# Half of a short last chunk left out on VectorE and TensorE, and VectorE's first blocks in its loop

### What does this kernel compute?

```python
q, k, v = xn @ wq + bq, xn @ wk + bk, xn @ wv + bv       # (n, H, DH), H = 8, 8, 4
scores = einsum('ehd,ehd->eh', q[dst], k[src]) * scale   # third layer: k[src] + 0.2 * rel[type]
m = segment_max(scores, dst)
ex = exp(scores - m[dst])
z = segment_sum(ex, dst)
agg = segment_sum((ex / z[dst])[:, :, None] * v[src], dst)
h = h + agg @ wo + bo
h = h + gelu(layernorm(h) @ w1 + b1) @ w2 + b2           # first two layers
```

### What was edited?

A block's number of whole chunks is read from its packed word. A last chunk with one or two slots is worked on in its first half alone, by VectorE (relation, product, head sums, weighting) and by TensorE (two matmuls instead of four). GpSimd now leaves out slots only from the fourth chunk on, and fetches the second and the third whole. VectorE's loop runs over all 49 blocks, where the first three and, in the third layer, the last one were written out; the parts of the older blocks stand behind a branch on the block's number.

```diff
+PARTIAL_FROM = 3
+HALF = CH // 2
+            def whole_chunks(self):
+                self.eng.reg_alu(self.whole, self.eng.snap((self.slots() + (CH - HALF - 1)) // CH), 1, ALU.max)
+                return self.eng.snap(self.whole, min_val=1, max_val=CPS)
...
+            def by_depth(eng, b, deep, part):
+                if isinstance(b, int):
+                    part(b)
+                    return
+                with eng.If(b >= DEPTH):
+                    part(deep)
+                    eng.nop()
+                with eng.Else():
+                    pick(eng, b, part, range(DEPTH))
+                    eng.nop()
...
                             with pool.If(slots_left > c * CH):
                                 free(c)
-                                with pool.If(slots_left >= (c + 1) * CH):
+                                if c < PARTIAL_FROM:
                                     gather(c, CH)
...
+                        def either(is_whole, do):
+                            if isinstance(is_whole, bool):
+                                do(CH)
+                                return
+                            with dve.If(is_whole):
+                                do(CH)
+                                dve.nop()
+                            with dve.Else():
+                                do(HALF)
+                                dve.nop()
                         def next_chunk(c):
                             if c:
-                                landed(c, slots)
+                                landed(c, slots if c >= PARTIAL_FROM else None)
+                            of_c = True if c == 0 or whole is None else whole > c
                             if typed:
                                 if c:
                                     products(c - 1)
-                                add_relation(c)
+                                either(of_c, lambda n: add_relation(c, n))
                             else:
-                                products(c)
+                                either(of_c, lambda n: products(c, n))
                             if c:
                                 head_sums(c - 1)
...
+                        either(True if whole is None else whole >= filled, end)
...
+                        with dve.Fori(0, filled if whole is None else whole) as c:
+                            chunk(c)
+                        if whole is not None:
+                            with dve.If(filled > whole):
+                                chunk(filled - 1, HALF)
+                                dve.nop()
                         dve.nop()
...
                             maxima(last, b, k, chunk0, filled)
...
+                        by_depth(dve, b, deep, older)
...
                             weight_sums(b)
                             even_out(b, k)
...
+                        by_depth(dve, b, deep, scales_of_older)
                         if exists(b):
-                            weigh(k, chunk0, filled)
+                            weigh(k, chunk0, filled, whole_chunks)
...
-                    iterate(dve, iteration)
+                    iterate(dve, iteration, 0, NB)
...
+                        with pe.Fori(0, filled if whole is None else whole) as c:
+                            chunk(c)
+                        if whole is not None:
+                            with pe.If(filled > whole):
+                                chunk(filled - 1, HALF)
+                                pe.nop()
+                            pe.nop()
```

More of the change, by code:

```diff
@@ L394, in __init__ @@
                 self.rounds = eng.alloc_register()
+                self.whole = eng.alloc_register()
                 eng.reg_mov(self.chunks, 0)
@@ L1296, in gather_round @@
                                 free(c)
-                                with pool.If(slots_left >= (c + 1) * CH):
+                                if c < PARTIAL_FROM:
                                     gather(c, CH)
[L1299 to L1302, removed]
+                                else:
+                                    with pool.If(slots_left >= (c + 1) * CH):
+                                        gather(c, CH)
+                                        pool.nop()
+                                    with pool.Else():
+                                        some(c)
+                                        pool.nop()
                                 pool.nop()
@@ L1343, in landed, with scores @@
                         dve.sem_inc(s["taken"], 1)
-                    def scores(b, k, chunk0, filled, meanwhile=lambda: None, slots=None):
+                    def scores(b, k, chunk0, filled, meanwhile=lambda: None, slots=None, whole=None):
                         q = ps_query.unsqueeze(1).broadcast_to([P, CH, D])
@@ L1358, in product, with by_heads, add_relation @@
                                 "p (s d) -> p s d", d=D)
-                        def add_relation(c):
-                            at = chunk_of(k, c, 0).rearrange("p s (h d) -> p s h d", h=H)
+                        def by_heads(ap, n):
+                            return ap[:, 0:n].rearrange("p s (h d) -> p s h d", h=H)
+                        def add_relation(c, n=CH):
                             if c >= 2:
@@ L1364, in add_relation, with products @@
                             nc.vector.tensor_tensor(
-                                product(c).rearrange("p s (h d) -> p s h d", h=H), at, rel_of(k, c).unsqueeze(2).broadcast_to([P, CH, H, DH]),
+                                by_heads(product(c), n), by_heads(chunk_of(k, c, 0), n),
+                                rel_of(k, c)[:, 0:n].unsqueeze(2).broadcast_to([P, n, H, DH]),
                                 ALU.add).then_inc(s["relk"], 1)
-                        def products(c):
+                        def products(c, n=CH):
                             if typed:
@@ L1373, in products, with head_sums @@
                                 dve.wait_ge(s["score"], chunk0 + c - 1)
-                            nc.vector.tensor_tensor(product(c), at, q, ALU.mult).then_inc(s["mul"], 1)
-                        def head_sums(c):
+                            nc.vector.tensor_tensor(product(c)[:, 0:n], at[:, 0:n], q[:, 0:n],
+                                                    ALU.mult).then_inc(s["mul"], 1)
+                        def head_sums(c, n=CH):
                             dve.wait_ge(s["mul"], chunk0 + c + 1)
@@ L1379, in head_sums @@
                             nc.vector.tensor_reduce(
[L1380 to L1383, removed]
+                                scw[:, slice(c * CH * H, c * CH * H + n * H) if isinstance(c, int) else
+                                    bass.ds(c * (CH * H), n * H)].rearrange("p (s h) -> p s h", h=H),
+                                by_heads(product(c), n), AX_X, ALU.add).then_inc(s["score"], 1)
+                        def either(is_whole, do):
[8 more added lines that the diff above has]
+                                dve.nop()
                         def next_chunk(c):
                             if c:
-                                landed(c, slots)
+                                landed(c, slots if c >= PARTIAL_FROM else None)
+                            of_c = True if c == 0 or whole is None else whole > c
                             if typed:
@@ L1411, in scores, with end @@
                                 settle(dve)
-                        if typed:
-                            products(filled - 1)
-                        head_sums(filled - 1)
+                        def end(n):
+                            if typed:
+                                products(filled - 1, n)
+                            head_sums(filled - 1, n)
+                        either(True if whole is None else whole >= filled, end)
                     def rel_of(k, c):
@@ L1472, in even_out, with weigh, chunk @@
                         scale_sums()
[L1474 to L1479, removed]
-                                                    ALU.mult).then_inc(s["weighted"], 1)
+                    def weigh(k, chunk0, filled, whole=None):
+                        def chunk(c, n=CH):
+                            at = chunk_of(k, c, 1)[:, 0:n].rearrange("p s (h d) -> p s h d", h=H)
+                            wt = exw[:, bass.ds(c * (CH * H), n * H)].rearrange("p (s h) -> p s h", h=H)
+                            nc.vector.tensor_tensor(at, at, wt.unsqueeze(3).broadcast_to([P, n, H, DH]),
+                                                    ALU.mult).then_inc(s["weighted"], 1)
+                        with dve.Fori(0, filled if whole is None else whole) as c:
[4 more added lines that the diff above has]
+                                dve.nop()
                         dve.nop()
@@ L1530, in row_free @@
                     def row_free(b):
-                        if not isinstance(b, int) or b >= OUT_RING:
```

(54 more changed lines are left out.)

### Where does the old version spend its time?

One profiled execution on the slowest core, in us unless ns is written; L12 is line 12 of the kernel. 1 busy time (PEld: TensorE's weight loads), 2 busy tenths in 40 slices (PEclk: granted clock), 3 DMA queues, 4 the chain that ended last, 5 costly groups with the idle time before them and its releaser, 6 DMA issues. The chain is left out here.

```text
span 4447.9 us, 97100 instructions
## 1 busy us (share of the span) xinstructions
PE 3552.0 (80%) x17667; PEld 2671.7 (60%) x17668; DVE 3505.1 (79%) x5216; ACT 1930.3 (43%) x4404; POOL 2767.1 (62%) x2759
## 2 busy tenths in 40 slices
PE   8876568798999999497888899999676667777776
PEld 6533256576777767365666677776454555555554
DVE  7644178788998888377888888886587999999997
ACT  3453234334444545253344445544453344444443
POOL 0045056777777765366777777762476777777764
PEclk9888689889999999798899999999686788878887
DMA  3363467777777776466777777773565666666663
GB/s 120 142 197 104 106 198 212 221 239 239 243 243 246 236 219 190 137 207 206 242 241 240 243 237 242 245 220 117 155 193 173 204 203 206 201 183 205 193 188 102
DMA packets 367616, 882.56 MB, mean 198 GB/s; under 512 B 140389, under 2 KB 152895, under 8 KB 367305
## 3 DMA queue, kind: packets, MB, share of 16 engines
q0 software_dynamic: 215280, 696.25, 52.1%
q1 hardware_dynamic: 151708, 182.79, 12.5%
q10 hardware_dynamic: 320, 0.84, 0.1%
HBM read 736.58 MB, written 143.30 MB: 198 GB/s over the span
## 5 line engine op out<-in xcount | busy, mean ns | idle before, releaser
L1268 POOL DMA_INDIRECT kv<-kv_dram,idx x2406 | 2401.4, 998 | 875.1 <-issue 697.5
L1928 PE MATMUL ps_acc<-kv,ident 128*128 x5232 | 1302.3, 412 | 11.7 <-DVE kv L1479 9.8
L1928 PEld LDWEIGHTS ps_acc<-kv,ident 128*128 128x128 f32 x5232 | 1097.3, 211 | 219.1 <-issue 44.6
L1379 DVE TENSOR_REDUCE sc<-products 128x32 f32<-128x1024 f32 (+2 forms) x654 | 785.6, 1212 | 23.6 <-DVE products L1374 19.5
L1479 DVE TENSOR_TENSOR kv<-kv,ps_q x654 | 753.6, 1216 | 27.1 <-issue 17.3
L1374 DVE TENSOR_TENSOR products<-kv,ps_q 128x1024 f32<-128x1024 f32 x436 | 524.1, 1220 | 138.0 <-DMA kv<-kv_dram,idx 68.9
L1696 ACT COPY agg<-ps_acc 128x256 f32<-128x256 f32 x147 | 54.8, 373 | 1069.8 <-PE ps_acc L1931 712.1
L486 PE MATMUL ps_t<-ident,xna 128*128 128x128 f32 x392 | 101.2, 348 | 465.0 <-ACT xna L1773 420.2
L2003 PE MATMUL ps_big<-xnaT,w_ffn 128*128 128x128 f32 x3136 | 375.8, 278 | 2.8 <-ACT xnaT L1761 2.8
L2003 PEld LDWEIGHTS ps_big<-xnaT,w_ffn 128*128 128x128 f32 x3136 | 359.7, 193 | 14.8 <-issue 3.5
L2016 PE MATMUL ps_w<-w_ffn,shared 128*128 128x256 f32 x1568 | 364.6, 386 | 0.0
(11 more groups left out here) (239 smaller groups left out, 5144.8 us busy)
## 6 DMA issues: line engine op xcount, KB each, us to landing
rec_dram<-rec_out SPq DMA_DIRECT2D x98, 512.0 KB
rec_in<-rec_dram SPq DMA_DIRECT2D x98, 512.0 KB, 5.4
kv<-kv_dram,idx POOLq DMA_INDIRECT x2406, 3.8
rec_by_node<-rec_in SPq DMA_DIRECT2D x49, 512.0 KB
windows<-kv SPq DMA_DIRECT2D x49, 384.0 KB
kv_dram<-rec_in SPq DMA_DIRECT2D x49, 256.0 KB
rec_out<-in_x SPq DMA_DIRECT2D x48, 128.0 KB
w_ffn<-in_L_gnn_w SPq DMA_DIRECT2D x4, 1024.0 KB, 10.7
```

Of the source, the lines that this page charges most:

```text
L1268: pool.indirect_dma_start(kv[:, u * W + slot, :], None, kv_dram[l], bass.IndirectOffsetOnAxis(ap=idx[:, u, slot:slot + 1], axis=0)).then_i ...
L1379: nc.vector.tensor_reduce(scw[:, slice(c * CH * H, (c + 1) * CH * H) if isinstance(c, int) else bass.ds(c * (CH * H), CH * H)].rearrange(" ...
L1928: mm = nc.tensor.matmul(ps_acc[:, 0:D], ident[:], at[:, :, slot, :].rearrange("p a d -> p (a d)"), start=False, stop=False, skip_group_che ...
```

### How long did it take before?

| | before |
|---|---|
| time, median of 3 runs | 4448.66 us (4448.37 to 4456.98) |
| profiled execution, own time | 4449.75 us |
| its span | 4447.9 us |
| TensorE matmul busy | 3552.0 us (80%) |
| VectorE busy | 3505.1 us (79%) |
| GpSimd busy | 2767.1 us (62%) |
| ScalarE busy | 1930.3 us (43%) |
| granted TensorE clock, mean | 0.881 |

### What was predicted before the run?

The prediction took GpSimd's gathers and VectorE to share the bound, with TensorE behind. From 4448.7 us it took off 80 for the halving and added 20 for branches: 4389 us, range 4335 to 4450.

### What happened to the run time?

Change in run time: +4.5%.

| | before | after |
|---|---|---|
| time, median | 4453.16 us (8 runs) | 4653.73 us (8 runs) |
| ratio | | 1.0449, 95% interval 1.0437 to 1.0460 |
| profiled execution, own time | 4449.75 us | 4674.37 us |
| its span | 4447.9 us | 4672.3 us |
| VectorE busy | 3505.1 us | 3392.7 us |

What follows compares the result with a forecast made beforehand.

Steps and rivals of the forecast that it cites:

- new branches on VectorE: VectorE: per-chunk branches hide behind 1.2 us operations, two on the block's depth do not; 0.15 us a block, 20 us in all.
- the strongest way to a slower kernel: VectorE: branches not hidden, three per block at 0.36 us each, 159 us, giving 4528 us; slower had chance 0.13.
- What the halving is worth: Half-filled last chunks: less VectorE work, limited by GpSimd's time to 128 us at the most; 80 us taken.
- 72 halved chunks: Ends of 147 blocks: with ends spread evenly, about 72 last chunks hold one or two slots.
- 144 us of VectorE's time: VectorE: saving 1.8 us for each of 48 halved chunks and 2.4 us for each of 24 in the third layer.
- GpSimd's gathers stand close behind: GpSimd nearly full, 869 of 900 us in the second layer, 1037 of 1090 in the third; gathers stay, capping the gain.
- the new branches at the chunks hide: VectorE: branches per chunk hide behind operations of 1.2 us; only the two on the block's depth stand among short ones.

### Why was the prediction wrong?

The prediction said 4389 us, 1.3% faster; the kernel became 4.5% slower, 4653.7 us against 4453.2.

**The main cause: the jump back of VectorE's loop ran into a stall of the code fetch in the first layer.** The change made the loop's code longer, from 223 to 284 instructions, and by the place where it came to lie it stretched over three of the blocks of 256 instructions in which code is fetched, with two instructions in the first. At a jump back VectorE's sequencer, the part that reads the instructions, stood still for 3.7 us (median of the layer), and two instructions later for another 2.5 (median); a packet of code starts in each of these holes. The sequencer runs ahead of the engine by a few operations, which hid some of it; about 4.9 us a block stayed (236 us in 48 jumps, against the same layer without the stall), and the first layer grew from 1197 to 1416 us. With eight semaphore increments that nothing waits for put ahead of the loop, and nothing else changed, the kernel took 4425.7 us: the stall is worth 228 us. With 97 put ahead of it, which by the count moves the same overhang to the third layer, it took 4665.5 us, with the third layer 237 us longer and the first as short as with eight.

**The step that failed** is the list of what the change adds. The prediction named "new branches on VectorE", priced each as instructions that are executed, and added 20 us. It never counted how long the loop's code becomes, so that the fetching of code stood at nothing, where it cost 228 us. Even the strongest way to a slower kernel that it named, 0.36 us for each of three branches in a block and 4528 us in all, was a price per branch and lay 126 us below what came. Where the same loop and branches were run alone, without the overhang, they cost 29 us. So the term for the branches was of the right order, 29 us for 20, and the loss came from elsewhere. A sign of it stood in the trace of the kernel before: GpSimd's sequencer has the same hole behind the jump back of its block loop there, 3.7 us (median) in the first layer and 0.2 in the other two, where it costs nothing that can be seen.

**What the halving is worth** was mis-sized, but in the right direction. The prediction took 80 us; alone the halving gave 61 (4393.3 us). It counted 72 halved chunks where there are 69, and took half of 1.2 us as saved for each operation, while a half operation takes 0.69 us, so that 0.53 are saved. In sum 144 us of VectorE's time were expected to go, and 112 went (3505.1 to 3392.6 us). That about half of it reaches the end came out, 61 of 112, but partly by luck, as the waits don't bear out the reason given, that GpSimd's gathers stand close behind: of some 55 us that VectorE idles more in the profile, 6 are waits for gathers, 9 waits for TensorE's feed-forward results, and 35 are put down to issue (17 before a block's first operation, 18 before the third layer's additions). So it isn't shown either that the new branches at the chunks hide, as the prediction had it; whether these 35 us come from them or from the register instructions at a block's head was not tested.

**Did the parts add up?** The halving alone is -61 us, the loop alone +29, and both together, without the stall, -29 (measured) against -32 (the sum). The stall's 228 us are the difference between the changed kernel with and without the eight increments, and add no check of their own; the check is the run with the stall in the third layer, which lost 240 us against the one without it.

**A trap in reading the result.** The profile of the changed kernel put 210 us of the idle time before VectorE's first operation of a block down to the gathers. GpSimd, however, waited 2.90 us for VectorE's sequencer at the jump looked at. The sequencer's own instructions decided it: a register operation that waits for nothing started 3.4 us after the jump, and with the eight increments ahead of the loop no wait for a gather was left before that operation.

### What carries over to other kernels?

When a change lengthens the body of a loop in which an engine is near its limit, count the loop's instructions, and look at the gap between the jump back and the first instruction of the next turn, layer by layer. Look in the kernel before as well, at every engine: a hole that other work hides there can come out in another engine, or after a change. If the same code is slow in one copy and not in another, shift it by a few harmless instructions before anything of the change is thrown away: here eight increments turned a loss of 4.5% into a gain of 0.6%. Judge the parts of a change only when each was run free of such an accident: the halving without the new loop is the better kernel, by 1.3% against the one before.

### What did the runs show of the hardware?

- A jump back within two blocks of code costs VectorE's sequencer 0.2 to 0.3 us, in loops of 223 to 292 instructions. Over three blocks it cost 3.7 us in the first layer (median) and 3.2 us in the third, and then 2.5 and 2.2 us (medians) at the next boundary. The Trainium skill, page "Runtime: NRT & Kernel Launch", section "Instruction fetch mechanics", states the two blocks of 256 instructions and that a branch out of them waits for a fetch. The traces agree: a packet of 8192 bytes starts on an instruction queue in each of the 96 holes of either run with the stall, and a spacing of 256 instructions puts the holes where they are in the run with 97 increments and leaves none in the run with eight.
- Packets of code are no proof of a stall that matters. From 1100 to 1600 us the kernel before has more of them (second fence) than the kernel after (first fence), and its VectorE did not wait at the jump; with eight increments ahead of VectorE's loop there are none in that stretch, so those of the kernel after were VectorE's.

```profile
q14 instruction: 81, 0.66, 0.4%
```

```profile
q14 instruction: 104, 0.85, 0.6%
```

- Those of the kernel before go with a hole in GpSimd's sequencer. Its block loop has 273 instructions in the first layer; the change makes them 225. Behind the jump back the sequencer stands still for 3.7 us, while the gathers that it has already handed to its engine go on with their usual 0.30 us between them:

```profile
L1308 POOLq COMPARE_BRANCH  x1: 45/45/45, 1406.4 to 1406.4; - x1
L1308 POOLq FUSED_REGOPS  x1: 65/65/65, 1410.2 to 1410.2; - x1
```

```profile
1409.65 0.95 POOL L1268 DMA_INDIRECT kv<-kv_dram,idx  x1 [0.30 <-issue]
```

With GpSimd's code as before and VectorE's loop lengthened and moved, the same stretch has 104 packets again; with GpSimd's and TensorE's code changed and VectorE's first blocks written out, it has none, and GpSimd's hole is 0.2 us. The first layer then became 17 us shorter and the second, which never had the hole, 15, so that closing it gave nothing that can be told from the halving. The same stall cost VectorE 4.9 us a block and GpSimd next to nothing: in these two cases it went by how much work the engine still had in hand.

- With VectorE's loop over all blocks and its two branches on the depth alone, without the halving, VectorE idled in the second layer 0.4 us a block more behind one branch on the depth and 0.2 us more behind the other, and what came of that depended on the stretch. Late in the second layer, blocks that had taken 22.3 us took 23.9; the same branches made the third layer only 3 us longer in all. VectorE waited for TensorE's feed-forward results 24 times in the second layer instead of 12; whether that makes the step of 1.6 us was not tested.
